# Expert layers with four slots for gathered and finished rows, and a selective scan with its turns on TensorE and ScalarE placed anew

**Profiler page.** The page is one execution under the profiler, slowest core; times in us unless marked ns, Lnnn a source line. Parts: engine busy times, 40 slices in busy tenths (PEclk is TensorE's granted clock), DMA queues, the critical chain, the costliest instruction groups (busy, mean ns, idle before and its releaser), DMA issues. The chain is left out here.

```text
span 3665.2 us, 44698 instructions
## 1 busy us (share of the span) xinstructions
PE 2767.1 (75%) x12400; PEld 1920.5 (52%) x12400; DVE 2214.8 (60%) x3940; ACT 1554.8 (42%) x2692; POOL 2025.2 (55%) x1649
## 2 busy tenths in 40 slices
PE   5788885999668888547995678778877866587772
PEld 4677774344557777546993233333333323476662
DVE  5655553566565554485331688998898898732232
ACT  4333333665443333234332656556556553432220
POOL 0466662222036666433554788888878685146665
PEclk9999997777589999859997789888889898698886
DMA  6011112010311111251222678778778785222222
GB/s 167 27 39 39 40 37 57 23 35 0 110 31 39 38 39 37 58 147 42 71 71 54 210 266 287 259 257 276 254 257 273 256 285 187 74 59 68 70 74 71
DMA packets 286355, 429.45 MB, mean 117 GB/s; under 512 B 58332, under 2 KB 195839, under 8 KB 286240
## 3 DMA queue, kind: packets, MB, share of 16 engines
q1 hardware_dynamic: 250784, 357.34, 29.8%
q0 software_dynamic: 35456, 70.86, 8.0%
HBM read 367.51 MB, written 62.39 MB: 117 GB/s over the span
## 5 line engine op out<-in xcount | busy, mean ns | idle before, releaser
L664 POOL DMA_INDIRECT m_rows<-rows_in,m_source x568 | 553.9, 975 | 697.5 <-SPq L579 221.4
L1547 POOL TENSOR_TENSOR s_dBu<-s_du,s_B_row 128x1024 f32<-128x1024 f32 x256 | 603.0, 2358 | 157.7 <-DVE s_dA L1863 149.6
L718 PE MATMUL m_Y_ps<-m_own,m_hid 128*128 128x128 f32 x4544 | 589.8, 285 | 132.1 <-ACT m_hid L764 72.9
L1592 PE MATMUL s_y_ps<-s_prod,ident 128*128 128x512 f32 x1024 | 536.6, 655 | 185.3 <-DVE s_prod L1870 185.3
L718 PEld LDWEIGHTS m_Y_ps<-m_own,m_hid 128*128 128x128 f32 x4544 | 554.8, 199 | 153.4 <-ACT m_hid L764 76.8
L1863 DVE TENSOR_TENSOR_SCAN s_dA<-s_dA,s_dBu 128x1024 f32<-128x1024 f32 x256 | 585.7, 2288 | 5.9 <-POOL s_dBu L1547 5.9
L702 PE MATMUL m_A_ps<-m_rowsT,m_own 128*128 128x256 f32 x2272 | 576.8, 387 | 10.8 <-issue 5.0
L1684 ACT ACTIVATE s_dA<-s_delta,s_decay 128x1024 f32<-128x1024 f32 x256 | 285.9, 1117 | 449.3 <-DVE s_prod L1870 441.0
L671 POOL DMA_INDIRECT rows_by_token<-m_y_sb,m_target x284 | 313.2, 1103 | 270.3 <-DVE m_y_sb L818 200.2
L1592 PEld LDWEIGHTS s_y_ps<-s_prod,ident 128*128 128x128 f32 x1024 | 200.0, 207 | 493.6 <-DVE s_prod L1870 286.1
L702 PEld LDWEIGHTS m_A_ps<-m_rowsT,m_own 128*128 128x128 f32 x2272 | 419.2, 195 | 63.4 <-issue 8.5
(11 more groups left out here) (239 smaller groups left out, 3719.7 us busy)
## 6 DMA issues: line engine op xcount, KB each, us to landing
s_B_row<-s_bc_rows SPq DMA_DIRECT2D x256, 512.0 KB
s_C_row<-s_bc_rows SPq DMA_DIRECT2D x256, 512.0 KB
rows_out<-m_y_sb SPq DMA_DIRECT2D x142, 128.0 KB
rows_in<-m_xs SPq DMA_DIRECT2D x64, 256.0 KB, 2.3
m_rows<-rows_in,m_source POOLq DMA_INDIRECT x568
s_got<-rows_by_token SPq DMA_DIRECT2D x16, 512.0 KB
m_got<-rows_by_token SPq DMA_DIRECT2D x32, 256.0 KB, 4.0
rows_by_token<-m_y_sb,m_target POOLq DMA_INDIRECT x284
```

The costliest lines, as they stand in the source:

```text
L664: pool.indirect_dma_start(rows[:, b % 2, r, :], None, c.rows_in, bass.IndirectOffsetOnAxis(source[:, 2 * b + r:2 * b + r + 1], 0)).then_in ...
L718: ins = nc.tensor.matmul(Y_ps[slot][:, r, :], hid[:, slot, f, at(r, P)], own[:, slot, W2 + f * D:W2 + (f + 1) * D], start=(f == 0), stop=( ...
L1547: nc.gpsimd.tensor_tensor(dBu[q % RING][:, :], du[s % 2][:, h, :], B_row[q % RING][:, :], ALU.mult).then_inc(dBu_ready, 1)
L1592: ins = nc.tensor.matmul(y_ps[:, at(cc, 512)], c.ident[:, :], prod[q % 2][:, at(cc, 512)], start=False, stop=(n == NS - 1))
```

**Old kernel.**

| | of the kernel before |
|---|---|
| time, median of 3 runs | 3667.72 us |
| the profiled execution | 3666.99 us, its span 3665.2 us |
| PE busy | 2767.1 us (75%) |
| DVE busy | 2214.8 us (60%) |
| POOL busy | 2025.2 us (55%) |
| ACT busy | 1554.8 us (42%) |

**Task.**

```python
x = x + 0.5 * moe0(layernorm(x))   # m0: 8 experts, top 2, gated: (silu(x W1a + b1a) * (x W1b + b1b)) W2 + b2
x = x + scan0(layernorm(x))        # s0: one state per channel
x = x + 0.5 * moe0(layernorm(x))   # m1
x = x + 0.5 * moe1(layernorm(x))   # m2: 8 experts, top 2, with a capacity: silu(x w1) w2
x = x + scan1(layernorm(x))        # s1: selective scan, 16 states per channel
x = x + 0.5 * moe1(layernorm(x))   # m3

# scan1, per sequence and channel, over 1024 positions and 16 states n
x = silu(conv4(x) + conv_b)
dt_r, B, C = split(x_dbl)                       # from x, per head
delta = softplus(dt_r dtw + dt_proj_b)
s_t = s_{t-1} * exp(delta_t * A[n]) + delta_t * x_t * B_t[n]
y_t = sum_n s_t[n] * C_t[n] + x_t * Dskip
out = (y * silu(z)) @ out_proj_w.T
```

**Change tried.** Expert layers: `rows` and `y_sb` get four slots each (`AHEAD = 4`) with a semaphore each. A block's gather waits for the turn of the block four before, a finish for the store of the block four before. The lag of the scatters grows from 3 to 4 blocks, the lead of m3's gathers from 3 to 5. The loops of TensorE, VectorE and SyncE go four blocks a round.

Selective scan: the turns of preparation are put into other slots, with conv, xd and dt interleaved by halves. The product of the skip weights leaves the start of a half and becomes a turn of its own in slots 3 and 28. The logarithm is taken by halves, the second in slot 0 of the next window, so that GpSimd's softening moves too. The statistics go by halves into slots 30 and 31, and the root is taken in slot 0 of the window that uses it.

```diff
@@ expert layers
+            AHEAD = 4
-            rows = rsb("rows", [P, 2, 2, D])
+            rows = rsb("rows", [P, AHEAD, 2, D])
-            y_sb = rsb("y_sb", [P, 2, 2, D])
+            y_sb = rsb("y_sb", [P, AHEAD, 2, D])
...
-            LEAD = 3
+            LEAD = 5
...
+            def rounds(n, u):
+                return (n - u + AHEAD - 1) // AHEAD
+
+            def all_blocks(eng, step):
+                for b in range(AHEAD + 2):
+                    step(b, b % 2, b % AHEAD, b // AHEAD, first=(b == 0))
+                with eng.Fori(0, (NBLK - 3) // AHEAD - 1) as i:
+                    for j in range(AHEAD + 2, 2 * AHEAD + 2):
+                        step(i * AHEAD + j, j % 2, j % AHEAD, i + j // AHEAD)
+                step(NBLK - 1, 0, (NBLK - 1) % AHEAD, (NBLK - 1) // AHEAD, last=True)
...
                 def load(b):
-                    wait(pool, rows_used, b - 1)
+                    wait(pool, rows_used, b - AHEAD + 1)
                     for r in range(2):
-                        pool.indirect_dma_start(rows[:, b % 2, r, :], None, c.rows_in,
+                        pool.indirect_dma_start(rows[:, b % AHEAD, r, :], None, c.rows_in,
...
-                LAG = 3
+                LAG = 4
...
-                def finish(b, slot):
+                def finish(b, slot, u, used):
                     dve.wait_ge(y_ready, b + 1)
-                    wait(dve, y_stored[slot], fills(b) * (32 if by_token else 16))
+                    wait(dve, y_stored[u], used * (32 if by_token else 16))
@@ selective scan: order of the banks
-                for role in ("conv", "xd", "dt"):
-                    order += [(role, t, k) for k in range(HALVES * HC)]
+                order += [("conv", t, k) for k in range(3)] + [("xd", t, 0), ("xd", t, 1), ("conv", t, 3)]
+                order += [("dt", t, 0), ("dt", t, 1), ("xd", t, 2), ("xd", t, 3), ("dt", t, 2), ("dt", t, 3)]
@@ GpSimd
-            GATHERS = [i for i in range(3, 24) if i not in (5, 8, 11)][0:2 * TILES]
-            SOFTEN = (2, 5, 8, 11)
+            GATHERS = [i for i in range(2, 26) if i not in (3, 6, 9, 12)][0:2 * TILES]
+            SOFTEN = (3, 6, 9, 12)
...
-                if s == -1 and i == 0:
-                    take_root(0)
+                if t is not None and i == 0:
+                    take_root(t)
...
-                if t is not None and ALLN - 5 <= i < ALLN - 2:
-                    for part in ((0,), (1,), (2, 3))[i - (ALLN - 5)]:
-                        soften(t, 0, part)
+                if t is not None and 26 <= i < 30:
+                    soften(t, 0, i - 26)
@@ TensorE
                 if n == 0:
                     wait(pe, y_gated, q // NS)
-                    pe.wait_ge(u_ready, (q // ALLN + 1) * HALVES)
-                    for cc in range(HC):
-                        nc.tensor.matmul(y_ps[:, at(cc, 512)], skip[:, h, :], u[q // ALLN % 2][:, h, at(cc, 512)],
-                                         start=True, stop=False)
                 pe.wait_ge(prod_ready, q + 1)
                 for cc in range(HC):
                     ins = nc.tensor.matmul(y_ps[:, at(cc, 512)], c.ident[:, :], prod[q % 2][:, at(cc, 512)],
-                                           start=False, stop=(n == NS - 1))
+                                           start=(n == 0), stop=(n == NS - 1))
...
+            def add_skip(s, h):
+                for cc in range(HC):
+                    nc.tensor.matmul(y_ps[:, at(cc, 512)], skip[:, h, :], u[s % 2][:, h, at(cc, 512)],
+                                     start=False, stop=False)
...
+            XD_AT, DT_AT = (16, 17, 22, 23), (20, 21, 24, 25)
+            CONV_AT = (9, 10, 11, 12, 14, 15, 18, 19)
...
-                if 0 <= s < SEQS and i in (4, 6):
-                    for k in range(i - 4, i - 2):
-                        project_z(s, k)
+                if 0 <= s < SEQS:
+                    if i in (3, 28):
+                        add_skip(s, (3, 28).index(i))
+                    if 4 <= i < 6:
+                        for k in range(2 * (i - 4), 2 * (i - 4) + 2):
+                            project_z(s, k)
...
-                    if 8 <= i < 16:
-                        convolve(t, (i - 8) // 2, (i - 8) % 2)
-                    if i in (16, 18):
-                        for k in range(i - 16, i - 14):
-                            project_x(t, k)
-                    if i in (19, 21):
-                        for k in range(i - 19, i - 17):
-                            project_dt(t, k)
+                    if i in CONV_AT:
+                        convolve(t, CONV_AT.index(i) // 2, CONV_AT.index(i) % 2)
+                    if i in XD_AT:
+                        project_x(t, XD_AT.index(i))
+                    if i in DT_AT:
+                        project_dt(t, DT_AT.index(i))
@@ ScalarE
-            def logarithm(t):
-                act.wait_ge(soft_act, t * 7 + 4)
+            def logarithm(t, h):
+                act.wait_ge(soft_act, t * 8 + h * 4 + 2)
                 wait(act, dBu_ready, (t - 1) * ALLN)
-                nc.scalar.activation(du[t % 2][:, :, :], e1[:, :, :], ACT.Ln).then_inc(soft_act, 1)
-                for k in (2, 3):
-                    Use("dt", t, k).taken(act)
+                nc.scalar.activation(du[t % 2][:, h, :], e1[:, h, :], ACT.Ln).then_inc(soft_act, 1)
...
+            CONV_AT, SILU_AT, XD_AT, DT_AT = (11, 13, 16, 20), (13, 20), (17, 18, 23, 24), (21, 22, 26, 27)
+            SUM_AT = (27, 29, 30, 31)
...
+                    if i == 0:
+                        logarithm(s, 1)
+                    if i == 1:
+                        rounded_part(s, 1)
...
+                    if i in (23, 28):
+                        exponent(t, (23, 28).index(i))
+                    if i == 24:
+                        logarithm(t, 0)
                     if i == 25:
-                        logarithm(t)
-                    if 26 <= i < 28:
-                        rounded_part(t, i - 26)
-                    if t + 1 < SEQS and 27 <= i < 31:
-                        scaled_rows(t + 1, i - 27)
+                        rounded_part(t, 0)
+                    if t + 1 < SEQS and i in SUM_AT:
+                        scaled_rows(t + 1, SUM_AT.index(i))
```

More of the change, by code:

```diff
@@ L600, in moe @@
             Y_ps = [rc.enter_context(nc.psum_tensor(f"{tag}_Y_ps{u}", [P, 2, D], F32)) for u in range(2)]
-            rows_loaded = [rsem(f"rows_loaded{u}") for u in range(2)]
+            rows_loaded = [rsem(f"rows_loaded{u}") for u in range(AHEAD)]
             rows_used = rsem("rows_used")
@@ L611, in moe @@
             y_copied = rsem("y_copied")
-            y_stored = [rsem(f"y_stored{u}") for u in range(2)]
+            y_stored = [rsem(f"y_stored{u}") for u in range(AHEAD)]
             block = rc.enter_context(nc.Block())
             out_v = c.rows_out.rearrange("(b r p) d -> b p r d", p=P, r=2)
-            LEAD = 3
+            LEAD = 5
             LAG_ADD = 2
@@ L637, in get_row @@
                 if k == 0 and (t == 0 or t in ends):
-                    for u in range(2):
-                        pool.wait_ge(y_stored[u], (full_at[part] + 1 - u) // 2 * 16)
+                    for u in range(AHEAD):
+                        pool.wait_ge(y_stored[u], rounds(full_at[part], u) * 16)
                 wait(pool, mine_added, (t - RINGS) * 2 + k + 1)
@@ L654, in send_x, with after, preceding @@
                 sp.dma_start(o_v[:, at(g, GRP), :], c.x[:, at(g, GRP), :]).then_inc(x_stored, 16)
-            def fills(b):
-                return b // 2
+            def rounds(n, u):
[7 more added lines that the diff above has]
+                step(NBLK - 1, 0, (NBLK - 1) % AHEAD, (NBLK - 1) // AHEAD, last=True)
+            def after(u, used):
+                return (u + 1) % AHEAD, used + (u + 1) // AHEAD
+            def preceding(u, used):
+                return (u - 1) % AHEAD, used - (u == 0)
+            assert (NBLK - 3) % AHEAD == 0
             @block.gpsimd
@@ L671, in scatter @@
                         pool.indirect_dma_start(c.rows_by_token, bass.IndirectOffsetOnAxis(target[:, 2 * b + r:2 * b + r + 1], 0),
-                                                y_sb[:, b % 2, r, :], None, bounds_check=2 * TOK - 1, oob_is_err=False
-                                                ).then_inc(y_stored[b % 2], 16)
-                LAG = 3
+                                                y_sb[:, b % AHEAD, r, :], None, bounds_check=2 * TOK - 1, oob_is_err=False
+                                                ).then_inc(y_stored[b % AHEAD], 16)
+                LAG = 4
                 for b in range(NBLK):
@@ L685, in _, with turn @@
                         scatter(b)
-                    for u in range(2):
-                        pool.wait_ge(y_stored[u], (NBLK + 1 - u) // 2 * 32)
+                    for u in range(AHEAD):
+                        pool.wait_ge(y_stored[u], rounds(NBLK, u) * 32)
             @block.tensor
             def _(pe):
```

(99 more changed lines are left out.)

4 lines of the change are left out of this document (1 added, 3 removed).

**Predicted.** The prediction took TensorE to bound the expert layers (neither TensorE nor GpSimd full in the last) and VectorE the scan, with GpSimd beside it. Its sum was 3668 - 70 - 35 - 40 = 3523 us, predicted 3520, range 3440 to 3600 us.

**Outcome.** New time over old: 0.9746, so faster.

The changed kernel took 3570.72 us (median of 9 runs, 3559.69 to 3575.62) against 3662.82 us of the kernel before (10 runs): ratio 0.9746, 95% interval 0.9729 to 0.9764, 92 us faster. The time lies in the predicted range, and 50 us above the predicted 3520 us.

The account below looks back on a forecast made before the run.

Parts of the forecast that it names:

- 70 us from the gated expert layers: Two gated expert layers: TensorE idles about 65 us in each; four slots return 35 us in each, 70 us together.
- 35 from the last one: Last expert layer: TensorE idles about 75 us of some 305; four slots return 35 us net.
- The scan is bound by VectorE, and its waits for TensorE return by half, 40 us: Selective scan: VectorE waits 47.6 us for prod buffers and 31.4 us for the finished sum; about half, 40 us, returns.
- Taking the skip product off the start of a half: Selective scan: with the spreading of the turns, this should return 40 us; no size of its own was given.
- VectorE waits for the previous content of a two-slot y_sb still being stored: Expert layers: waits of 186.1 us (gated) and 121.6 us (plain) come from pending stores, holding hid and TensorE; four slots remove them.
- TensorE's idle time in the expert layers: Expert layers: TensorE idles about 65 us in each gated layer and about 75 us in the last; four slots recover part.
- The 5 us charged to the last layer for its longer lead: Last expert layer: the longer lead pushes four more GpSimd transfers behind the last block, costing about 5 us.
- The slower outcome that was feared, GpSimd falling behind in the scan: Scan: GpSimd falls behind VectorE, adding 80 us, while layers gain 40 us: 3710 us; chance of slower 0.04.

**Why the prediction was right in its time and wrong in its parts.**

The prediction was 3520 us, in a range of 3440 to 3600 us: 70 us from the gated expert layers, 35 from the last one and 40 from the scan. The kernel took 3570.72 us. The time lay in the range by luck: the two traces differ by 99.4 us, and of these the scan gave about 97 and the expert layers about 2.

The main cause of the gain is the placing of TensorE's and ScalarE's turns (z, conv, xd and dt, the pieces of preparing work between the steps) in the selective scan. With the skip product at the start of a half, where it was before, and all else of the change in place, the kernel took 3615.32 us with the old turns and 3545.42 us with the new: 69.9 of the 98.7 us by which the latter beat the kernel before on that chip (3644.17 us). The scan's 256 steps took 1016.3 us with the one and 943.7 us with the other. With the skip product moved, the old turns cost less: 3591.39 us, about 40 us more than the changed kernel (3551.6 us, estimated by its ratio), and 990.8 us for the steps and not 942.8. The turns alone are thus worth 40 to 70 us of the gain, by what stands beside them.

**"The scan is bound by VectorE, and its waits for TensorE return by half, 40 us": the mechanism held, the size was off by more than two.** The term was taken as half of VectorE's 79 us of waits for TensorE. All of it came back: VectorE was idle 88.4 us within the scan before and 2.4 us after, and the scan went from 1032.7 to 942.8 us. The waits came from TensorE's order and not from its load: the turns of xd stood where ScalarE had not yet made their input, and the sums of the products, on which VectorE's two buffers hang, lay behind them. These are the rows of the `xd` turn and of the skip product, before and after, from the groups by line (count, busy us, mean ns, then idle us before them and what ended it):

```profile
L1588 PE MATMUL s_y_ps<-s_u,s_skip 128*128 128x512 f32 x64 | 55.9, 1026 | 11.7 <-DVE s_y L1857 11.7
...
L1640 PE MATMUL s_bank<-s_u,s_w_xd 128*96 128x512 f32 x64 | 38.8, 714 | 27.3 <-ACT s_u L1716 26.7 <-ACT s_xd L1742 0.5
```

```profile
L1645 PE MATMUL s_bank<-s_u,s_w_xd 128*96 128x512 f32 x64 | 33.4, 604 | 1.3 <-ACT s_delta L1760 1.2
...
L1598 PE MATMUL s_y_ps<-s_u,s_skip 128*128 128x512 f32 x64 | 30.1, 592 | 0.0
```

The turn's own wait, 27.3 us, became 1.3 us. There is a second part: before, TensorE stood idle and then worked at the lower clock. The granted clock over the scan was 0.90 before and 0.96 after (1.00 is 2.4 GHz, 0.50 is 1.2 GHz). The skip product behind the `xd` turn's wait of 3.50 us ran at 0.50, 1061 ns a matmul; after the change it ran at 1.00, 592 ns. Such a wait thus cost its own length and the slower work after it, and "half" had no ground in the rows.

**"Taking the skip product off the start of a half" was named as a second source: it is none by itself.** With it alone put back the kernel took 3545.42 us, ratio 0.9726 to the kernel before, no slower than the full change at 0.9746. Beside the old turns it cost 23.9 us (3615.32 less 3591.39). That it was late there because the turns before it in TensorE's queue were late is read from the timeline; what the two do to each other was not tried further. Some 16 us of the scan's steps came from the rest of the change, the logarithm and statistics by halves or GpSimd's slots (1032.7 to 1016.3), and no run tells which.

**"VectorE waits for the previous content of a two-slot y_sb still being stored": this step failed, and with it most of 105 us of the forecast.** With four slots the two waits were 199.2 and 119.1 us, as before (186.1 and 121.6). The row said only that no engine's record matched the release; the store was put in from the code. What VectorE waited for was the other semaphore of that instruction, TensorE's finished block: in the trace of the kernel before, TensorE's update of it is recorded at most 0.26 us before VectorE went on in all 79 of these waits, while the last recorded landing of a store lay at least 2.3 us back. With the scan changed alone and two slots everywhere the kernel was as fast as with the whole change (ratio 0.9748 against 0.9746).

**TensorE's idle time in the expert layers was put at some 65 us in each gated one, which was about right, and at 75 in the last, which was too low; four slots could not reach it.** It comes with GpSimd's runs of indirect transfers: while GpSimd issues four a block, almost without a gap, finished results of TensorE are taken up microseconds late. Two kernels show it, both on one chip, where the kernel before took 3640.94 us. With the scatters of the gated layers replaced by plain stores from SyncE, which leave the rows in block order, a block took 5.43 us and not 6.31, 61 us less in each layer; TensorE was busy 373.93 of 375 us, and the kernel took 3408.86 us. With the last layer's returning rows fetched by plain transfers from SyncE, consecutive rows and not the indexed ones, and added two blocks later, its later blocks took 3.77 us and not 6.01, all its blocks 265.3 us and not 374.3, and the kernel took 3412.18 us. Both edits change the issuing engine and drop the index at once; which of the two counts was not separated. The 5 us charged to the last layer for its longer lead were 0.6 us (51.5 to 52.2 us from the last finished block to the end).

**The slots did remove a wait, and another stood behind it.** Before, TensorE began to turn a block's rows in the gated layers on average 2.1 us after GpSimd had issued the block's second gather; after, 7.6 and 7.7 us. TensorE's waits for gathered rows fell from 98.8 us (74 times) to 37.4 us (4 times) in the whole kernel, yet a block of these layers fell by only 0.13 us. Each gated layer gained 9 us in its blocks, and 19 us went back elsewhere: the openings of the four layers, from the first gather to the first finished block, took 13.2 us more, and the ends of the gated ones 6.1 us more. With four free slots GpSimd opens the two plain layers with 14 gathers in one run. The timeline of the changed kernel at the start of the third expert layer:

```profile
1670.88 1.07 POOL L682 DMA_INDIRECT m_rows<-rows_in,m_source  x1 [66.74 <-POOLq L196]
...
1680.42 1.95 PE L736 MATMUL m_Y_ps<-m_own,m_hid 128*128 128x128 f32 x16
...
1682.44 0.94 POOL L682 DMA_INDIRECT m_rows<-rows_in,m_source  x1 [0.30 <-issue]
1683.69 0.94 POOL L682 DMA_INDIRECT m_rows<-rows_in,m_source  x1 [0.30 <-issue]
...
1684.94 0.94 POOL L682 DMA_INDIRECT m_rows<-rows_in,m_source  x1 [0.30 <-issue]
1686.19 0.94 POOL L682 DMA_INDIRECT m_rows<-rows_in,m_source  x1 [0.30 <-issue]
1687.43 0.94 POOL L682 DMA_INDIRECT m_rows<-rows_in,m_source  x1 [0.30 <-issue]
1690.91 0.42 DVE L835 COPY m_y_sb<-m_Y_ps 128x256 f32<-128x256 f32 x1 [10.83 <-remote]
1690.96 1.08 ACT L777 ACTIVATE m_hid<-m_A_ps 128x512 f32<-128x512 f32 x2 [9.70 <-remote]
...
1691.30 1.18 POOL L682 DMA_INDIRECT m_rows<-rows_in,m_source  x1 [2.93 <-remote]
```

The block's last product ended at 1682.37 by the record. VectorE, ScalarE and GpSimd all went on between 1690.9 and 1691.3 us, 8.5 us later, after the last gather of the run had been issued (1688.37). That the run of gathers is what held them is read from this and was not tried at the opening of a layer. In the kernel with the changed scan and two slots the run was eight gathers long, and VectorE took the same result 0.04 us after the end of the product:

```profile
1674.08 1.95 PE L718 MATMUL m_Y_ps<-m_own,m_hid 128*128 128x128 f32 x16
...
1676.07 0.42 DVE L822 COPY m_y_sb<-m_Y_ps 128x256 f32<-128x256 f32 x1 [3.18 <-PE m_Y_ps L718]
```

**The slower outcome that was feared, GpSimd falling behind in the scan, did not come:** VectorE waited 5.9 us for `dBu` before, and after there is no such wait. The two halves of the error, some 103 us too much for the expert layers (105 forecast, about 2 measured between the two traces; 6.3 us by the two kernels with two and four slots on one chip) and some 57 us too little for the scan (40 forecast, about 97 measured), cancelled in part. That is why the time lay in the range: luck, for the larger of the two forecasts had failed.

**What to carry to other kernels.**

On an engine that works in order, place a side task by when its input is ready and not by when there is room: a turn that waited 3.5 us for another engine held everything behind it here, and the product on which the bound engine hangs is the one to look for there. A wait whose releaser the profile does not name is no evidence for the cause that the code suggests; see whether the same instruction waits on a second semaphore, and change that cause alone, before sizing a gain by it. Where GpSimd issues indirect transfers without a gap, count them per block: kernels in which two of four a block were replaced by plain transfers of SyncE took about 140 us less here, and four slots for two brought about 6 us. Those kernels left out the indexing, which the program needs, so the 140 us are what the indexed transfers cost and not yet a gain.

**What the runs showed of the hardware that was not expected.**

Finished results of TensorE reached VectorE, ScalarE and GpSimd microseconds after their recorded end while GpSimd issued indirect transfers one after the other (0.94 us each, 0.30 us between them): 8.5 us in the run of 14 above, about 3 to 4 us in the gated layers, and 10.8 us at one block of the last layer, where ten transfers were issued in a row. It happened in runs of four a block, in the gated layers and in the later part of the last one, and in the run of 14 at the start of a layer; it did not at two a block with gaps, where blocks went at 3.7 us and TensorE was busy throughout. By the trace TensorE's semaphores themselves were updated only then, four updates between 1690.88 and 1691.04 us in the run above. The recorded ends of matmuls are modelled, so the lateness is one by the record. Whether the results or only their signals are held up, and by what, was not tried.

The Trainium skill, "SBUF — State Buffer", section "SBUF: two separate sides", says that engine ports and DMA ports are disjoint, so that a DMA cannot be slowed by a compute operation and vice versa, and that TensorE never waits for another engine's port. No run here tests whether the ports are what delays a result. On the time the measurement decides: with as many bytes, of consecutive rows, moved by SyncE's transfers the last layer's blocks went from 6.01 to 3.77 us, so the indexed transfers from GpSimd did slow other engines' work, by whatever way.
